# The softmax sums of an attention layer are inverted on the vector engine instead of by a logarithm and an exponential on the scalar engine

## The chip, the cores and the metric

The kernel runs on one core of a Trainium2 chip. The metric is the time of one execution on the device, in microseconds (us), as the median of several executions. The engines are named as in the profile: PE (the tensor engine), DVE (vector), ACT (scalar), POOL (GpSimd) and SP (its queue issues the transfers). PEld is the loading of weights into PE.

## The reference, cut to what matters

Two layers run over 128 independent graphs of 128 nodes with 256 features. The first is a graph attention layer. The second, which the change touches, is multi-head attention (8 heads of 32 features) over the same graphs, whose logits get the logarithm of the clipped adjacency added, then an output projection, a residual and a layer norm:

```
q, k, v = heads of (x @ W.T + b)
logits = einsum('bhqd,bhkd->bhqk', q, k) / sqrt(32)
logits = logits + log(clip(adj, 1e-8))
attn = softmax(logits)                       # exp(logits) / sum(exp(logits))
out = einsum('bhqk,bhkd->bhqd', attn, v)
out = out @ Wo.T + bo
return layer_norm(x + out) * gamma + beta
```

## The kernel before, in words

The 128 graphs are worked in 32 groups of 4 (`Group(0)` to `Group(31)`, T = 32). For the second layer a group is split into two pairs of graphs (p = 0 and 1), so there are 64 pairs. All five engines run an order of work that is written out by hand: `enter()` for the first groups, 28 times `iteration(t)` (t = 6 to 33), and `leave()` for the last. In one iteration the engines hold work of several groups at once: group t-5 and t-4 in attention, t-3 and t-2 in aggregation and projection, t-1 in the first projection. Within an engine instructions run strictly in this order; between engines they are ordered by semaphores.

For one pair the second layer goes like this:

- PE writes the scores of 4 row blocks into the banks `s_ps` (L430). DVE takes 4 maxima of them (`row_max`, L1059) and splits the result in two parts (`split_shifts`, L1066 and L1068). PE transposes that (L436), DVE spreads it (`spread_shiftsT`, L1074), and PE writes the scores again, transposed and shifted (`shifted_scores`, L443 and L449).
- ACT takes the exponential of the 4 banks (`exp_scores`, L758), and POOL multiplies by the clipped adjacency (`mask_probs`, L1372).
- PE's `attend` sums the masked exponentials into the bank `a_ps` (L476, semaphore `summed`) and multiplies them with the values into the bank `o_ps` (L484, semaphore `attended`). Both are 128 partitions by 512 columns in f32.
- ACT's `log_of_sums` (L762) and `invert_sums` (L766) make the inverse of the sums, as exp(-ln(sum)), in `rinv` in SBUF. DVE's `normalise` (L1082) multiplies `o_ps` by it into `OT`.
- ACT rounds `OT` into an upper part (`upper_OT`, L737), DVE subtracts for the lower part (`lower_OT`, L1087), and PE's `project_out` multiplies both with the output weights into `a_ps` again (L501 and L508; it waits for `OT_ready` first and for `OT_split` ahead of L508).
- DVE takes mean and variance of that (`mean_variance`, L1102 and L1106), ACT the inverse deviation, and DVE scales (`scale_rows`, L1126). POOL applies gamma and beta, and SP stores.

PE's next `attend` waits for `scaled_ready` of the pair before. In `iteration(t)` DVE's order is:

```
split_shifts(t-5, 1), make_logits, mean_variance(t-6, 1), spread_shiftsT(t-5, 1), scale_rows(t-6, 1), ...,
make_x1T(t-3, 1), normalise(t-5, 0), row_max x2, lower_OT(t-5, 0), row_max x2, invert_sum0, split_shifts(t-4, 0),
mean_variance(t-5, 0), spread_shiftsT(t-4, 0), scale_rows(t-5, 0), clip_adj, make_x1T(t-2, 0),
normalise(t-5, 1), row_max x3, lower_OT(t-5, 1), row_max
```

`make_x1T` (L1052) waits for PE's aggregation (L389). `invert_sum0` (L1045) takes the reciprocal of 128x4 sums of the first layer with DVE's own reciprocal instruction.

Of the kernel before, what the change touches and what calls it, by code (L numbers as in the profile page):

```python
# [7 lines left out]
B, N, D = 128, 128, 256  # L8
# [3 lines left out]
C = D // P  # L12
# [3 lines left out]
S = 2  # L16
# [54 lines left out]
def gat_then_attention(nc, xT, adj, adjT, fc_w, fc_wT, vectors, qk_b, wT, row_vectors, out):  # L71
    with ExitStack() as ctx:
        def sb(name, *shape):
            return ctx.enter_context(nc.sbuf_tensor(name, [P, *shape], F32))
# [11 lines left out]
        def sem(name):  # L86
            return ctx.enter_context(nc.semaphore(name))
# [39 lines left out]
        shifts = sbr("shifts", R, DK)  # L127
        shiftsT = sbr("shiftsT", S * C, N)
        probs = [sb("probs0", R, S, C, N), sb("probs1", R, S, C, N)]
        log_sums, rinv = sb("log_sums", C, S, N), sb("rinv", C, S, N)  # L130
        OT = sb("OT", C, S, N)
        OT_parts = halves_of("OT", C, S, N)
        stats, mean_var = sb("stats", S, 6), sb("mean_var", S, 2)
# [32 lines left out]
        shiftsT_filled, shiftsT_ready = sem("shiftsT_filled"), sem("shiftsT_ready")  # L166
        sT_filled, exp_ready, probs_ready = sem("sT_filled"), sem("exp_ready"), sem("probs_ready")
        summed, attended = sem("summed"), sem("attended")
        log_sum_ready, rinv_ready = sem("log_sum_ready"), sem("rinv_ready")
        residT_ready = sem("residT_ready")  # L170
        OT_ready, OT_hi_ready, OT_split = sem("OT_ready"), sem("OT_hi_ready"), sem("OT_split")
        y_filled, stats_ready, var_ready = sem("y_filled"), sem("stats_ready"), sem("var_ready")
# [58 lines left out]
        def nth(k, p):  # L231

            return PAIRS * k.n + p
# [457 lines left out]
        def _(act):  # L691
# [65 lines left out]
                    act.wait_ge(sT_filled, nth(k, p) + 1)  # L757
                fn(probs[p][:, r, :, :, :], s_ps[r][:, :], ACT.Exp).then_inc(exp_ready, 1)  # L758

            def log_of_sums(k, p):  # L760
                act.wait_ge(summed, nth(k, p) + 1)
                fn(log_sums[:, :, :, :], a_ps[:, :], ACT.Ln).then_inc(log_sum_ready, 1)  # L762

            def invert_sums(k, p):
                act.wait_ge(log_sum_ready, nth(k, p) + 1)
                fn(rinv[:, :, :, :], log_sums[:, :, :, :], ACT.Exp, scale=-1.0).then_inc(rinv_ready, 1)  # L766

            def inverse_deviation(k, p):

                m = nth(k, p)  # L770
# [5 lines left out]
            def enter():  # L776
                add_out_bias(Group(0), 1)
                upper_xT(Group(2))
                copy_v(Group(0), 1)
                add_out_bias(Group(0), 0)  # L780
                copy_k(Group(0), 1)
                copy_k(Group(0), 0)
                exp_first_layer(Group(1), 0)
                exp_first_layer(Group(1), 1)
                copy_q(Group(0), 1)
                exp_first_layer(Group(1), 2)
                copy_q(Group(0), 0)
                upper_xT(Group(3))
                exp_first_layer(Group(1), 3)
                copy_fp(Group(2), 0)  # L790
                copy_v(Group(0), 0)
                copy_fp(Group(2), 3)
                copy_attenT(Group(1))
                upper_x1T(Group(1))
                add_out_bias(Group(1), 0)
                copy_fp(Group(2), 2)
                copy_fp(Group(3), 3)
                exp_scores(Group(0), 0, 0)
                exp_scores(Group(0), 0, 1)
                copy_fp(Group(2), 1)  # L800
                exp_scores(Group(0), 0, 2)
                exp_scores(Group(0), 0, 3)
                copy_fp(Group(3), 2)
                copy_q(Group(1), 0)
                copy_q(Group(1), 1)
                log_of_sums(Group(0), 0)
                invert_sums(Group(0), 0)
                exp_first_layer(Group(2), 0)
                copy_k(Group(1), 1)
                upper_OT(Group(0), 0)  # L810
                for r in range(3):
                    exp_scores(Group(0), 1, r)
                copy_k(Group(1), 0)
                exp_scores(Group(0), 1, 3)
                exp_first_layer(Group(2), 1)
                exp_first_layer(Group(2), 2)
                add_out_bias(Group(1), 1)
                inverse_deviation(Group(0), 0)
                exp_first_layer(Group(2), 3)
                copy_fp(Group(3), 1)  # L820
                upper_xT(Group(4))
                copy_fp(Group(3), 0)
                copy_v(Group(1), 1)
                log_of_sums(Group(0), 1)
                copy_attenT(Group(2))
                exp_scores(Group(1), 0, 0)
                exp_scores(Group(1), 0, 1)
                invert_sums(Group(0), 1)
                exp_scores(Group(1), 0, 2)
                exp_scores(Group(1), 0, 3)  # L830
                copy_fp(Group(4), 0)
                upper_x1T(Group(2))
                exp_first_layer(Group(3), 0)
                exp_first_layer(Group(3), 1)
                copy_fp(Group(4), 1)
                exp_first_layer(Group(3), 2)
                copy_v(Group(1), 0)
                exp_first_layer(Group(3), 3)
                copy_fp(Group(4), 3)
                copy_fp(Group(4), 2)  # L840
                upper_OT(Group(0), 1)
                copy_k(Group(2), 1)
                copy_attenT(Group(3))
                copy_k(Group(2), 0)
                upper_xT(Group(5))

            def leave():
                inverse_deviation(Group(T - 4), 1)
                copy_q(Group(T - 2), 0)
                copy_q(Group(T - 2), 1)  # L850
                for r in range(R):
                    exp_scores(Group(T - 3), 1, r)
                log_of_sums(Group(T - 3), 0)
                invert_sums(Group(T - 3), 0)
                upper_x1T(Group(T - 1))
                upper_OT(Group(T - 3), 0)
                copy_v(Group(T - 2), 0)
                add_out_bias(Group(T - 2), 1)
                inverse_deviation(Group(T - 3), 0)
                add_out_bias(Group(T - 2), 0)  # L860
                copy_k(Group(T - 1), 1)
                for r in range(R):
                    exp_scores(Group(T - 2), 0, r)
                log_of_sums(Group(T - 3), 1)
                invert_sums(Group(T - 3), 1)
                copy_v(Group(T - 2), 1)
                upper_OT(Group(T - 3), 1)
                copy_k(Group(T - 1), 0)
                inverse_deviation(Group(T - 3), 1)
                copy_q(Group(T - 1), 0)  # L870
                copy_q(Group(T - 1), 1)
                for r in range(R):
                    exp_scores(Group(T - 2), 1, r)
                log_of_sums(Group(T - 2), 0)
                invert_sums(Group(T - 2), 0)
                upper_OT(Group(T - 2), 0)
                add_out_bias(Group(T - 1), 0)
                inverse_deviation(Group(T - 2), 0)
                copy_v(Group(T - 1), 0)
                for r in range(R):  # L880
                    exp_scores(Group(T - 1), 0, r)
                log_of_sums(Group(T - 2), 1)
                invert_sums(Group(T - 2), 1)
                upper_OT(Group(T - 2), 1)
                inverse_deviation(Group(T - 2), 1)
                for r in range(R):
                    exp_scores(Group(T - 1), 1, r)
                log_of_sums(Group(T - 1), 0)
                invert_sums(Group(T - 1), 0)
                copy_v(Group(T - 1), 1)  # L890
                upper_OT(Group(T - 1), 0)
                add_out_bias(Group(T - 1), 1)
                log_of_sums(Group(T - 1), 1)
                invert_sums(Group(T - 1), 1)
                upper_OT(Group(T - 1), 1)
                inverse_deviation(Group(T - 1), 0)
                inverse_deviation(Group(T - 1), 1)

            def iteration(t):
# [5 lines left out]
                if lives(t - 5):  # L905
                    exp_scores(Group(t - 5), 1, 0)
                    exp_scores(Group(t - 5), 1, 1)
                    exp_scores(Group(t - 5), 1, 2)
                    exp_scores(Group(t - 5), 1, 3)
                    log_of_sums(Group(t - 5), 0)  # L910
                    invert_sums(Group(t - 5), 0)
                if lives(t - 2, 1):
                    exp_first_layer(Group(t - 2), 0)
                    exp_first_layer(Group(t - 2), 1)
# [28 lines left out]
                    exp_scores(Group(t - 4), 0, 2)  # L943
                    exp_scores(Group(t - 4), 0, 3)
                if lives(t - 5):
                    log_of_sums(Group(t - 5), 1)
                    invert_sums(Group(t - 5), 1)
                    upper_OT(Group(t - 5), 1)
                if lives(t - 4):
                    copy_v(Group(t - 4), 1)  # L950
# [46 lines left out]
        def _(dve):  # L997
# [77 lines left out]
                                select_col[:, :].unsqueeze(2).to_broadcast([P, S * C, N]), ALU.mult).then_inc(shiftsT_ready, 1)  # L1075

            def normalise(k, p):
                dve.wait_ge(rinv_ready, nth(k, p) + 1)
                dve.wait_ge(attended, nth(k, p) + 1)
                if is_last(k):  # L1080
                    dve.wait_ge(OT_split, nth(k, p))
                v.tensor_tensor(OT[:, :, :, :], o_ps[:, :].rearrange("p (c s n) -> p c s n", c=C, s=S), rinv[:, :, :, :],  # L1082
                                ALU.mult).then_inc(OT_ready, 1)
# [456 lines left out]
```

## Time and profile before

| | |
|---|---|
| median of 3 runs | 911.65 us (911.51 to 913.74) |
| the profiled execution's own time | 914.68 us |
| its span, first to last instruction | 912.8 us |
| PE busy | 888.0 us, 97% |
| DVE busy | 693.8 us, 76% |
| POOL busy | 685.9 us, 75% |
| ACT busy | 610.4 us, 67% |
| mean granted clock of PE | 0.995 |

The busy times are of one profiled execution. An engine's busy share tells how much room it has on average; whether an instruction there delays the kernel is read from the places where another engine waits for it.

### The profile page before, as it was taken

How to read it: one execution, taken by the hardware profiler on the slowest of the kernel's cores; microseconds unless marked ns; L12 is line 12 of the kernel's file. 1: busy time of each engine (PE TensorE's matmuls, PEld its weight loads, DVE VectorE, ACT ScalarE, POOL GpSimd, SP SyncE). 2: the span in 40 equal slices, each digit the busy share in tenths (PEclk: the TensorE clock that was granted, in tenths of full speed). 3: DMA queues.
4: the chain of work that ended last, by engine and by line, in shares of the span. 5: the costliest groups of instructions: out<-in, count | busy, mean ns of one | idle time of the engine just before them, and what ended most of it. 6: DMA issues, size and time to landing. Idle time of an engine off the chain costs nothing.

```text
span 912.8 us, 33393 instructions
## 1 busy us (share of the span) xinstructions
PE 888.0 (97%) x14246; PEld 799.9 (88%) x14246; DVE 693.8 (76%) x1397; ACT 610.4 (67%) x1321; POOL 685.9 (75%) x546
## 2 busy tenths in 40 slices
PE   8899999999999999999999999999999999999976
PEld 7788999989999898999998899999899999887865
DVE  4568778878777867877787787788787778777676
ACT  4565777666677676677766667777667776765543
POOL 2367877787977778887778888777879777777764
PEclk9999999999999999999999999999999999999998
DMA  5102222121222121121212122121112221111011
GB/s 196 48 25 71 71 60 61 59 59 49 71 72 60 51 69 48 60 72 60 71 49 71 44 64 71 60 61 58 53 55 72 71 60 49 37 37 36 25 37 35
DMA packets 33410, 54.31 MB, mean 59 GB/s; under 512 B 2928, under 2 KB 20848, under 8 KB 33264
## 3 DMA queue, kind: packets, MB, share of 16 engines
q1 hardware_dynamic: 33264, 52.19, 18.5%
q8 instruction: 113, 1.85, 0.8%
q14 instruction: 33, 0.27, 0.1%
HBM read 35.40 MB, written 16.78 MB: 57 GB/s over the span
## 4 chain that ended last, share of the span: by engine, by line
PE 91%; DVE 4%; ACT 2%; issue 1%; POOL 1%; DMA 0%; SPq 0%; DVEq 0%; ACTq 0%
PE f_ps L337 39%; PE a_ps L508 9%; PE s_ps L430 7%; PE a_ps L476 7%; PE s_ps L449 6%; PE f_ps L389 6%; PE o_ps L484 6%; PE s_ps L443 3%; PE a_ps L501 3%; PE f_ps L379 1%; PE f_ps L372 1%; DVE neg_max L1059 1%; PE s_ps L436 1%; ACT probs L758 1%; DVE OT_lo L1087 1%
## 5 line engine op out<-in xcount | busy, mean ns | idle before, releaser
L1372 POOL TENSOR_TENSOR probs<-probs,adj_clip 128x512 f32<-128x512 f32 x252 | 335.2, 1347 | 98.6 <-ACT probs L758 98.3
L1059 DVE TENSOR_REDUCE neg_max<-s_ps 128x4 f32<-128x512 f32 x256 | 163.6, 679 | 3.2 <-PE s_ps L430 3.2
L1052 DVE SCALAR_TENSOR_TENSOR x1T<-f_ps,cols,xT_in 128x512 f32<-128x512 f32 x64 | 48.1, 751 | 149.9 <-PE f_ps L389 149.5
L758 ACT ACTIVATE probs<-s_ps 128x512 f32<-128x512 f32 x256 | 132.6, 603 | 30.4 <-PE s_ps L449 27.4
L1384 POOL TENSOR_TENSOR out_gamma<-scaled,rows 128x512 f32<-128x512 f32 x63 | 84.4, 1340 | 27.4 <-DVE scaled L1126 27.4
L1087 DVE TENSOR_TENSOR OT_lo<-OT,OT_hi 128x512 fp32r<-128x512 f32 x64 | 87.8, 1372 | 2.0 <-ACT OT_hi L737 2.0
L1364 POOL TENSOR_TENSOR x1T_lo<-x1T,x1T_hi 128x512 fp32r<-128x512 f32 x62 | 78.0, 1277 | 12.6 <-ACT x1T_hi L726 12.6
L1358 POOL TENSOR_TENSOR atten<-exp,rinv 128x512 f32<-128x512 f32 x32 | 33.4, 1042 | 70.3 <-DVE rinv L1045 70.3
L1393 POOL TENSOR_TENSOR out_sb<-out_gamma,rows 128x512 f32<-128x512 f32 x63 | 82.4, 1307 | 0.2
L772 ACT ACTIVATE log_var<-mean_var,eps_col 128x2 f32<-128x2 f32 x64 | 19.0, 297 | 94.1 <-DVE mean_var L1106 93.2
L1353 POOL TENSOR_TENSOR xT_lo<-xT_in,xT_hi 128x512 fp32r<-128x512 f32 x62 | 79.2, 1297 | 3.7 <-ACT xT_hi L704 3.7
L337 PE MATMUL f_ps<-fcw_hi,xT_hi 128*128 128x258 f32 x256 | 79.9, 312 | 1.4 <-ACT fp L708 1.0
L508 PE MATMUL a_ps<-wo_hi,OT_hi 128*128 128x256 f32 x252 | 76.0, 302 | 3.2 <-DVE OT_lo L1087 3.2
L337 PE MATMUL f_ps<-wv_hi,x1T_hi 128*128 128x256 f32 x256 | 76.1, 297 | 1.3 <-DVE x1T_lo L1295 1.3
L430 PE MATMUL s_ps<-KT,QT 32*128 32x128 f32 x2048 | 75.1, 283 | 1.4 <-ACT probs L758 1.2
L747 ACT ACTIVATE KT<-f_ps,cols 128x512 f32<-128x512 f32 x64 | 44.1, 689 | 47.4 <-PE f_ps L337 47.4
L430 PEld LDWEIGHTS s_ps<-KT,QT 32*128 32x128 f32 x2048 | 63.0, 186 | 14.0 <-issue 13.6
L337 PE MATMUL f_ps<-fcw_lo,xT_hi 128*128 128x258 f32 x256 | 73.6, 287 | 0.0
L337 PE MATMUL f_ps<-fcw_hi,xT_lo 128*128 128x258 f32 x256 | 73.6, 287 | 0.0
L337 PE MATMUL f_ps<-wv_lo,x1T_hi 128*128 128x256 f32 x256 | 72.4, 283 | 0.0
L337 PE MATMUL f_ps<-wv_hi,x1T_lo 128*128 128x256 f32 x256 | 72.3, 282 | 0.0
L476 PE MATMUL a_ps<-probs,ones 128*32 128x128 f32 x2048 | 70.8, 280 | 0.4 <-POOL probs L1372 0.3
(131 smaller groups left out, 2634.2 us busy)
## 6 DMA issues: line engine op xcount, KB each, us to landing
xT_in<-in_xT SPq DMA_DIRECT2D x32, 512.0 KB, 3.6
out<-out_sb SPq DMA_DIRECT2D x63, 256.0 KB, 2.2
adj_in<-in_adj SPq DMA_DIRECT2D x32, 256.0 KB, 2.8
adjT_in<-in_adjT SPq DMA_DIRECT2D x32, 256.0 KB, 3.3
w_in<-in_wT SPq DMA_DIRECT2D x1, 1024.0 KB, 8.3
fcw_nat<-in_fc_w SPq DMA_DIRECT2D x1, 256.0 KB, 2.9
fcw_in<-in_fc_wT SPq DMA_DIRECT2D x1, 256.0 KB, 4.6
rows<-in_row_vectors SPq DMA_DIRECT2D x1, 256.0 KB, 9.7
```

Of the source, the lines that this page charges most:

```text
L337: last = mm(psum, a, b, start=(n == 0), stop=(n == len(steps) - 1))
L430: last = mm(s_ps[r][:, j * N:(j + 1) * N], QT[k.parity][q, o, S * p + s, :], KT[k.parity][q, o, S * p + s, :], start=True, stop=True)
L476: last = mm(a_ps[r * DK:(r + 1) * DK, n], ones[:, :], probs[p][:, r, s, o, :], start=True, stop=True)
L508: last = mm(y_ps[:, s * D:(s + 1) * D], x, w, start=False, stop=(s == S - 1 and n == len(steps) - 1))
L758: fn(probs[p][:, r, :, :, :], s_ps[r][:, :], ACT.Exp).then_inc(exp_ready, 1)
L1059: v.tensor_reduce(neg_max[:, r, :], s_ps[r][:, :].rearrange("p (j n) -> p j n", j=S * C), AX_X, ALU.max, negate=True).then_inc(max_ready, 1)
L1087: v.tensor_tensor(OT_parts[1][:, :, :, :], OT[:, :, :, :], OT_parts[0][:, :, :, :].bitcast(F32), ALU.subtract).then_inc(OT_split, 1)
L1353: g_.tensor_tensor(xT_parts[u.parity][1][:, c, :, :], xT_in[u.third][:, c, :, :], xT_parts[u.parity][0][:, c, :, :].bitcast(F32), ALU.subt ...
L1364: g_.tensor_tensor(x1T_parts[k.parity][1][:, c, :, :], x1T[k.parity][:, c, :, :], x1T_parts[k.parity][0][:, c, :, :].bitcast(F32), ALU.sub ...
L1372: g_.tensor_tensor(probs[p][:, r, :, :, :], probs[p][:, r, :, :, :], adj_clip[:, S * p:S * (p + 1), :].unsqueeze(2).to_broadcast([P, S, C, ...
L1384: g_.tensor_tensor(out_gamma[:, :, :], scaled[:, :, :], gamma_row[:, :].unsqueeze(1).to_broadcast([P, S, D]), ALU.mult).then_inc(gamma_rea ...
L1393: g_.tensor_tensor(out_sb[p][:, :, :], out_gamma[:, :, :], beta_row[:, :].unsqueeze(1).to_broadcast([P, S, D]), ALU.add).then_inc(out_read ...
```

## The change

ACT's two functions and all their calls go. DVE's `normalise` waits for the sums itself, takes their reciprocal from the bank `a_ps` into `rinv` with one instruction of 128 partitions by 512 columns, waits for it, and then multiplies as before. The tile `log_sums` and one semaphore go.

```diff
-            def log_of_sums(k, p):
-                act.wait_ge(summed, nth(k, p) + 1)
-                fn(log_sums[:, :, :, :], a_ps[:, :], ACT.Ln).then_inc(log_sum_ready, 1)
-
-            def invert_sums(k, p):
-                act.wait_ge(log_sum_ready, nth(k, p) + 1)
-                fn(rinv[:, :, :, :], log_sums[:, :, :, :], ACT.Exp, scale=-1.0).then_inc(rinv_ready, 1)
-
...
             def normalise(k, p):
+                dve.wait_ge(summed, nth(k, p) + 1)
+                v.reciprocal(rinv[:, :, :, :], a_ps[:, :].rearrange("p (c s n) -> p c s n", c=C, s=S)).then_inc(rinv_ready, 1)
                 dve.wait_ge(rinv_ready, nth(k, p) + 1)
                 dve.wait_ge(attended, nth(k, p) + 1)
```

## Rows read from the trace of the kernel before

**Rows 1.** The page's first part: busy us, share, instructions of each engine.
```profile
PE 888.0 (97%) x14246; PEld 799.9 (88%) x14246; DVE 693.8 (76%) x1397; ACT 610.4 (67%) x1321; POOL 685.9 (75%) x546
```
**Rows 2.** Stretches: us, busy of PE, PEld, DVE, ACT, POOL; clock, DMA, GB/s.
```profile
440.32:467.19 26.87, 26.87 (x446) 24.35 (x446) 21.35 (x44) 18.94 (x41) 21.61 (x17) 1.00 0.20 61
...
870.00:900.00 30.00, 23.45 (x458) 20.46 (x456) 21.23 (x37) 14.93 (x30) 20.53 (x15) 0.94 0.09 29
```
**Rows 3.** Waits from 94 to 846 us: who for whom, us, times, longest.
```profile
DVE x1T L1052 <- PE f_ps L389: 141.5, 56, 4.5
PEld s_ps L443 <- DVE shiftsT L1074: 9.1, 37, 1.1
```
**Rows 4.** Groups of ACT and DVE by line: busy us, mean ns, idle before.
```profile
L766 ACT ACTIVATE rinv<-log_sums 128x512 f32<-128x512 f32 x64 | 40.5, 633 | 2.0
L762 ACT ACTIVATE log_sums<-a_ps 128x512 f32<-128x512 f32 x64 | 40.1, 627 | 1.2 <-PE a_ps L476 1.2
...
L1059 DVE TENSOR_REDUCE neg_max<-s_ps 128x4 f32<-128x512 f32 x256 | 163.6, 679 | 3.2 <-PE s_ps L430 3.2
```
**Rows 5.** DVE's small instructions, line by line: ns minimum/median/maximum.
```profile
L1045 DVE RECIPROCAL rinv<-sum x32: 158/161/180, 21.9 to 825.3; 128x4 f32<-128x4 f32 x32
...
L1066 DVE TENSOR_REDUCE shifts<-neg_max x64: 161/170/172, 41.9 to 889.8; 128x16 fp32r<-128x16 f32 x64
...
L1068 DVE TENSOR_TENSOR shifts<-neg_max,shifts x64: 174/946/1184, 42.1 to 890.0; 128x16 fp32r<-128x16 f32 x64
...
L1106 DVE BATCH_NORM_AGGREGATE mean_var<-stats x128: 148/181/185, 64.4 to 907.1; 128x2 f32<-128x6 f32 x128
...
L1313 DVE CAST fcw_hi<-o_ps x1: 150/150/150, 8.6 to 8.6; 128x4 fp32r<-128x4 f32 x1
```
**Rows 6.** DVE's order of time in one iteration: start, us, instruction, idle before.
```profile
444.44 0.75 DVE L1052 SCALAR_TENSOR_TENSOR x1T<-f_ps,cols,xT_in 128x512 f32<-128x512 f32 x1 [1.93 <-PE f_ps L389]
445.10 0.68 DVE L1082 TENSOR_TENSOR OT<-o_ps,rinv 128x512 f32<-128x512 f32 x1
...
446.89 1.10 DVE L1087 TENSOR_TENSOR OT_lo<-OT,OT_hi 128x512 fp32r<-128x512 f32 x1
...
449.43 1.00 DVE L1068 TENSOR_TENSOR shifts<-neg_max,shifts 128x16 fp32r<-128x16 f32 x1
...
451.47 0.66 DVE L1074 TENSOR_TENSOR shiftsT<-s_ps,select_col 128x512 fp32r<-128x512 f32 x1
...
456.56 0.75 DVE L1052 SCALAR_TENSOR_TENSOR x1T<-f_ps,cols,xT_in 128x512 f32<-128x512 f32 x1 [3.08 <-PE f_ps L389]
457.23 0.68 DVE L1082 TENSOR_TENSOR OT<-o_ps,rinv 128x512 f32<-128x512 f32 x1
...
459.62 1.78 DVE L1087 TENSOR_TENSOR OT_lo<-OT,OT_hi 128x512 fp32r<-128x512 f32 x1
...
465.99 0.66 DVE L1074 TENSOR_TENSOR shiftsT<-s_ps,select_col 128x512 fp32r<-128x512 f32 x1
```
**Rows 7.** PE's order of time in the same iteration.
```profile
448.75 0.36 PE L508 MATMUL a_ps<-wo_hi,OT_hi 128*128 128x256 f32 x1
...
452.34 0.51 PE L443 MATMUL s_ps<-shiftsT,ones_r 32*128 32x512 f32 x4
...
462.61 0.36 PE L508 MATMUL a_ps<-wo_hi,OT_hi 128*128 128x256 f32 x1
...
467.08 0.51 PE L443 MATMUL s_ps<-shiftsT,ones_r 32*128 32x512 f32 x4
```
**Rows 8.** POOL's order of time in the same iteration.
```profile
444.90 2.55 POOL L1372 TENSOR_TENSOR probs<-probs,adj_clip 128x512 f32<-128x512 f32 x2
449.36 1.04 POOL L1358 TENSOR_TENSOR atten<-exp,rinv 128x512 f32<-128x512 f32 x1 [1.91 <-DVE rinv L1045]
...
459.57 4.22 POOL L1372 TENSOR_TENSOR probs<-probs,adj_clip 128x512 f32<-128x512 f32 x3
```
**Rows 9.** Waits from 846 us to the end, in the same columns.
```profile
DVE OT L1082 <- ACT rinv L766: 7.3, 3, 3.8
```

More of the change, by code:

```diff
@@ L129, in gat_then_attention @@
         probs = [sb("probs0", R, S, C, N), sb("probs1", R, S, C, N)]
-        log_sums, rinv = sb("log_sums", C, S, N), sb("rinv", C, S, N)
+        rinv = sb("rinv", C, S, N)
         OT = sb("OT", C, S, N)
@@ L168, in gat_then_attention @@
         summed, attended = sem("summed"), sem("attended")
-        log_sum_ready, rinv_ready = sem("log_sum_ready"), sem("rinv_ready")
+        rinv_ready = sem("rinv_ready")
         residT_ready = sem("residT_ready")
@@ L805, in enter @@
                 copy_q(Group(1), 1)
-                log_of_sums(Group(0), 0)
-                invert_sums(Group(0), 0)
                 exp_first_layer(Group(2), 0)
@@ L823, in enter @@
                 copy_v(Group(1), 1)
-                log_of_sums(Group(0), 1)
                 copy_attenT(Group(2))
@@ L827, in enter @@
                 exp_scores(Group(1), 0, 1)
-                invert_sums(Group(0), 1)
                 exp_scores(Group(1), 0, 2)
@@ L852, in leave @@
                     exp_scores(Group(T - 3), 1, r)
-                log_of_sums(Group(T - 3), 0)
-                invert_sums(Group(T - 3), 0)
                 upper_x1T(Group(T - 1))
@@ L863, in leave @@
                     exp_scores(Group(T - 2), 0, r)
-                log_of_sums(Group(T - 3), 1)
-                invert_sums(Group(T - 3), 1)
                 copy_v(Group(T - 2), 1)
@@ L873, in leave @@
                     exp_scores(Group(T - 2), 1, r)
-                log_of_sums(Group(T - 2), 0)
-                invert_sums(Group(T - 2), 0)
                 upper_OT(Group(T - 2), 0)
@@ L881, in leave @@
                     exp_scores(Group(T - 1), 0, r)
-                log_of_sums(Group(T - 2), 1)
-                invert_sums(Group(T - 2), 1)
                 upper_OT(Group(T - 2), 1)
@@ L887, in leave @@
                     exp_scores(Group(T - 1), 1, r)
-                log_of_sums(Group(T - 1), 0)
-                invert_sums(Group(T - 1), 0)
                 copy_v(Group(T - 1), 1)
@@ L892, in leave @@
                 add_out_bias(Group(T - 1), 1)
-                log_of_sums(Group(T - 1), 1)
-                invert_sums(Group(T - 1), 1)
                 upper_OT(Group(T - 1), 1)
@@ L909, in iteration @@
                     exp_scores(Group(t - 5), 1, 3)
-                    log_of_sums(Group(t - 5), 0)
-                    invert_sums(Group(t - 5), 0)
                 if lives(t - 2, 1):
@@ L945, in iteration @@
                 if lives(t - 5):
-                    log_of_sums(Group(t - 5), 1)
-                    invert_sums(Group(t - 5), 1)
                     upper_OT(Group(t - 5), 1)
```

## The prediction

> **What bounds the kernel now.** I read the page's busy shares first. PE is busy 97% of the span, DVE 76%, ACT 67% [rows 1]. I then took one iteration of the steady part out of the trace by stretches: it lasts 26.87 us, PE is busy for all of it at clock 1.00, DVE for 21.35 us and ACT for 18.94 us [rows 2]. The iterations repeat to a hundredth of a microsecond, and there are 28 of them, 752 us of the 912.8. So PE's own work is the period. Nothing taken off ACT can shorten it there, since PE has no idle time to give back. What can lengthen it is PE waiting.
>
> The waits tell who could cause that. DVE waits 141.5 us for PE's aggregation between 94 and 846 us, in 56 places, two in each iteration [rows 3]. PE waits for almost nothing, but the largest wait of its weight loads is for DVE's `shiftsT` (L1074), 37 times in that stretch, a quarter of a microsecond each: PE and DVE meet there nearly without slack.
>
> Last I laid DVE's and PE's orders of time side by side [rows 6, 7]. DVE's iteration has two halves. Each begins with `make_x1T`, released by PE (at 444.44 and at 456.56, after 1.93 and 3.08 us idle), then comes `normalise`, then a run of instructions without a gap down to `shiftsT` and `scaled`. DVE's idle 5 us lie ahead of `make_x1T`, and the reciprocal stands behind it. The sums are complete when PE leaves L476, before `make_x1T` starts, but DVE's order forbids using that idle time. So the whole reciprocal lands in the run between PE's aggregation and PE's next deadline.
>
> **The change part by part.** *ACT loses* 64 logarithms and 64 exponentials, 40.1 + 40.5 = 80.6 us busy [rows 4]. In the steady part this is worth nothing: DVE starts `OT` at 445.10, straight behind `make_x1T`, and never waits for ACT there. Near the end DVE does wait for ACT's `rinv`, 7.3 us in three places [rows 9].
>
> *DVE gains* 64 reciprocals of 128x512. The trace has none of that size, so its cost R is bounded. From below: a DVE instruction over 512 columns takes 679 ns [rows 4], and I see no reason for a reciprocal to be quicker, so 0.68 us. From above, without any fixed part: 161 ns for 4 columns [rows 5], times 128, is 20.6 us. What lies between depends on how 161 ns divide into a fixed part and 4 columns. A reduction over 16 columns takes 170 ns and one over 512 takes 679, so an ordinary column costs 509/496 = 1.03 ns. The fixed parts of ordinary small instructions, by rows 5, are then 148 - 6 = 142 ns (aggregate, at its minimum), 150 - 4 = 146 (cast) and 170 - 16 = 154 (reduce). Each ns of fixed part that I subtract too much or too little becomes 128 ns of the large instruction. With 157, 3 ns above the largest of these, the reciprocal costs an ordinary column, R = 0.68 us. With 146 it costs 3.75 ns per column, R = 2.07 us. With 142 it is 4.75 ns, R = 2.57 us. With 128, as far below 142 as the known ones spread (14 ns), it is 8.2 ns, R = 4.33 us. The cast of 4 columns is the nearest instruction in kind, one input and 4 columns, and it is 11 ns shorter than the reciprocal: I read that as columns that cost several steps. I take the middle of 2.57 and 4.33, R = 3.45 us, and keep 0.68 and 4.33 as ends of the range; 20.6 would leave no fixed part at all, where even a 2-to-6-column instruction takes 148 ns, and I leave it out.
>
> The trace's hint is thus 161 ns against 150 for four columns [rows 5]. The Trainium skill (VectorE: DVE Perf Modes, "First, the fixed hardware budget") says that the reciprocal is an iterative divide with a repeat count of 8; if that means eight passes a column, it speaks against this change and would give the 4.33 us end; a pipelined chain would give 0.68 us. No row here has 512 columns of it.
>
> *First half of the iteration.* `OT` must wait for the reciprocal, so it comes R + 0.03 = 3.48 us later. `lower_OT` took 1.10 us where 0.68 is its time alone, because POOL was at work until 447.45 [rows 6, 8]; that late it finds POOL idle and gets 0.42 us back. `OT_lo` ends at 447.99 + 3.48 - 0.42 = 451.05, where PE wanted it at 448.75 [rows 7]: PE stalls 2.3 us. `shiftsT` ended at 452.13 and now ends at 452.13 + 3.06 = 455.19. PE takes it 0.04 us later, against 452.34 before: 2.9 us later in all, of which 2.3 are the stall already counted. First half: 2.9 us.
>
> *Second half.* The run is the same, anchored on PE's aggregation. `lower_OT` waited 1.10 us there for POOL [rows 6, 8], and POOL's row of three masks still stands in its way; I give back about 0.5 us of the wait. `OT_lo` ends at 461.40 + 3.0, against PE's 462.61: a stall of 1.8. `shiftsT` ended at 466.65, 0.4 us ahead of PE's L443 at 467.08. A shift of about 3.1 us leaves 2.7 us. Second half: 2.7 us.
>
> *Who waits behind.* POOL's atten (L1358), gamma and x1T_lo, and PE's next `attend` (by `scaled_ready`), move with DVE and have over half a microsecond more slack than `shiftsT`. DVE's busy time becomes 21.35 + 6.9 = 28.3 us in a period of 26.87 + 5.6 = 32.5 us, so DVE isn't full; the order, not the sum, sets the time.
>
> *The sum.* 28 iterations x 5.6 = 157 us. The two pairs of `enter` at about 2.5 us each give 5. The six pairs of `leave`: where DVE had waited for ACT, ACT's 1.3 us and the idle time are replaced, so two cost about 0.9 each; the other four cost 2.4 to 3.5; together 14 us. Total 157 + 5 + 14 = 176 us. The profiled execution would span 912.8 + 176 = 1089 us, and take 1.9 more. Its own 914.68 is 3.0 above the median of 911.65, so the median should be 911.65 + 176 = 1088 us.
>
> **The rivals.**
>
> *A. The reciprocal costs one ordinary column per column* (R = 0.68 + 0.03). For it: 161 ns is the same as the minimum of the 16-column reduction [rows 5]. Against it: 11 ns more than the cast. First half: `lower_OT` would start at 447.60, behind POOL's masks, and be late by 0.29 only; L1068 still waits for POOL's atten; `shiftsT` ends at 452.42, and PE starts L443 about 0.15 us late. Second half: `lower_OT` stays inside the wait for POOL that it had, and nothing is late. 28 x 0.15 to 0.25 = 4 to 7 us, less some 2 us at the end: 911.65 + 3.5 = 915 us. It decides from R below about 0.9 us. Chance 0.30, of which a bit over half is slower by more than 0.3%.
>
> *B. It ends on the other side.* As A, but L1068, which took 1.00 us [rows 6] where its quickest takes 0.17 [rows 5], keeps its end time, since it ends when POOL's instruction does. Then `shiftsT` is not late at all, and only the end of the kernel counts, where three waits for `rinv` of 7.3 us [rows 9] shrink, some 3 us on the path: 909 us. It needs R under 0.7 us and POOL's atten not moved by the late `invert_sum0`, which stands behind the reciprocal; that speaks against it. Chance 0.05.
>
> *C. Eight steps a column*, R = 4.33 us. Each of 64 pairs costs 0.88 us more than in my forecast: 1088 + 56 = 1144 us. For and against as above. The Trainium skill's repeat count, quoted above, would be this case. Chance 0.12.
>
> *D. PE's clock falls in the stalls.* Between 870 and 900 us PE was busy 23.45 of 30 us, and the mean clock there is 0.94, against 1.00 in the steady part [rows 2]. In my forecast PE is busy 26.87 of 32.5 us, 83% against 78%. At 0.94, PE's 26.87 us take 1.7 us more, 28 times: 48 us, so 1136 us. Against it: only part of the slowdown lies outside the stalls. Chance 0.08.
>
> **How the numbers follow.** Forecast, R between 2 and 4 us and a clock near full: 0.45. For R = 2.07 the same sum gives 5.6 - 2 x 1.38 = 2.84 us a period and about 1000 us in all; for 4 us it gives 1123. The range goes from 912, to take in most of rival A, to 1123; outside remain B, C and D, and a little of A, about 2 in 10 with their overlap. Slower by over 0.3%: 0.45 + 0.12 + 0.08 + 0.17 of A = 0.82. Within 0.3% (2.7 us, about what this kernel's measurement can tell from no change): 0.12. Faster: 0.06.
>
> **What would show it.** In the changed kernel's groups, RECIPROCAL 128x512 x64 with its mean is the first thing: 3.45 us is mine, 0.68 is A, 4.33 is C. The iteration should last 32.5 us. PE's waits should name DVE OT_lo ahead of `project_out` (some 2 us, 56 times) and `shiftsT` ahead of L443 (0.6 to 0.9 us). ACT should be busy 80 us less, with `log_sums` gone. The clock row shows D. The prediction is wrong if R is under 1 us, or if DVE's idle time ahead of `make_x1T` vanishes, which would mean that DVE itself had become the bound.

## The result, and the profile after

The changed kernel takes 1135.2 us (1133.9 to 1136.9), the kernel before 912.7: a ratio of 1.2435, interval 1.2415 to 1.2454. The forecast was 1088 us with a range of 912 to 1123. The direction held, and so did DVE's lateness as the main part of the cost, but the time lies 12 us above the range.

The page of the changed kernel: span, then busy us (share) and instructions of each engine, then granted clock of PE in tenths for 40 slices.

```profile
span 1133.6 us, 33329 instructions
...
PE 976.1 (86%) x14246; PEld 863.9 (76%) x14246; DVE 842.9 (74%) x1461; ACT 526.7 (46%) x1193; POOL 672.3 (59%) x546
...
PEclk9999998898998999899898899898998998998898
...
L1051 DVE RECIPROCAL rinv<-a_ps 128x512 f32<-128x512 f32 x64 | 214.2, 3347 | 4.1 <-PE a_ps L476 4.1
L737 ACT ACTIVATE OT_hi<-OT 128x512 fp32r<-128x512 f32 x64 | 40.3, 630 | 314.3 <-DVE OT L1056 314.3
```

Three things are new against [rows 1, 4]. The reciprocal costs 3347 ns. PE's 14246 matmuls are the same, yet they are busy 976.1 us instead of 888.0. And the clock is no longer full all along. The span grew by 220.8 us; split by PE that is 88.1 us more busy and 132.7 us more idle. This is bookkeeping and no cause yet: slow matmuls can lie where PE would have stalled anyway.

DVE's order of time in one iteration (start, us, instruction, idle before), to be laid beside [rows 6]:

```profile
575.76 0.75 DVE L1024 SCALAR_TENSOR_TENSOR x1T<-f_ps,cols,xT_in 128x512 f32<-128x512 f32 x1 [2.18 <-PE f_ps L389]
576.43 3.35 DVE L1051 RECIPROCAL rinv<-a_ps 128x512 f32<-128x512 f32 x1
579.81 0.69 DVE L1056 TENSOR_TENSOR OT<-o_ps,rinv 128x512 f32<-128x512 f32 x1
...
581.61 0.68 DVE L1061 TENSOR_TENSOR OT_lo<-OT,OT_hi 128x512 fp32r<-128x512 f32 x1
...
585.67 0.66 DVE L1046 TENSOR_TENSOR shiftsT<-s_ps,select_col 128x512 fp32r<-128x512 f32 x1
...
590.60 0.75 DVE L1024 SCALAR_TENSOR_TENSOR x1T<-f_ps,cols,xT_in 128x512 f32<-128x512 f32 x1 [2.93 <-PE f_ps L389]
...
609.12 0.75 DVE L1024 SCALAR_TENSOR_TENSOR x1T<-f_ps,cols,xT_in 128x512 f32<-128x512 f32 x1 [2.17 <-PE f_ps L389]
```

The first half, from one `x1T` to the next, lasts 14.84 us where it was 12.12; `OT_lo` ends 6.53 us behind the start of `x1T` instead of 3.55. The idle time ahead of `x1T` is still there. The iteration lasts 33.36 us here; over the steady part most iterations are 33.35 or about 34.8 us, 34.1 on average, where before each was 26.87 [rows 2]. In the longer ones the first half lasts 16.25 us.

PE's waits between 94 and 1060 us, with their releasers:

```profile
PEld f_ps L337 <- ACT fp L708: 68.9, 27, 2.6
PEld f_ps L337 <- ACT V L752: 64.9, 28, 2.3
...
PEld s_ps L443 <- DVE shiftsT L1046: 8.1, 28, 1.1
...
PEld a_ps L508 <- DVE OT_lo L1061: 1.3, 1, 1.3
```

PE's large waits are for ACT's copies of `fp` and `V`, not for DVE's `OT_lo`, which the prediction had named. In PE's order of time these are two stalls in the iteration above; the last four lines belong to `project_out` behind the second one:

```profile
581.49 0.39 PE L337 MATMUL f_ps<-fcw_hi,xT_hi 128*128 128x258 f32 x1 [2.35 <-ACT fp L708]
...
596.54 0.50 PE L337 MATMUL f_ps<-x1T_hi,wk_hi 128*128 128x512 f32 x1 [1.89 <-ACT V L752]
...
600.41 0.41 PE L508 MATMUL a_ps<-wo_hi,OT_hi 128*128 128x256 f32 x1
600.62 0.41 PE L508 MATMUL a_ps<-wo_lo,OT_hi 128*128 128x256 f32 x1
...
601.57 0.28 PE L508 MATMUL a_ps<-wo_hi,OT_hi 128*128 128x256 f32 x1
601.69 0.28 PE L508 MATMUL a_ps<-wo_lo,OT_hi 128*128 128x256 f32 x1
```

The clock in stretches of the same kernel (columns as in [rows 2]):

```profile
591.00:596.00 5.00, 3.65 (x42) 2.93 (x34) 4.97 (x5) 0.62 (x2) 5.00 (x5) 1.00 0.16 52
598.00:601.20 3.20, 3.20 (x16) 3.14 (x15) 2.33 (x9) 1.63 (x2) 1.19 (x1) 0.50 0.02 5
```

Behind a stretch in which PE was idle for 1.4 of 5 us, the clock is at 0.50, the 1.2 GHz level, in a stretch in which PE has no idle time at all. The matmuls of `project_out` start 0.21 us apart there (600.41, 600.62), and 0.12 us apart once the clock is back (601.57, 601.69), which is their distance in the kernel before. Over the whole span the clock fell 48 times, for some 178 us together. At half rate that costs PE 89 us of work, about the 88.1 us by which its busy time grew.

### The profile page after: what moved, and what is told of

It reads as the page before. It is cut to its first block, busy times and chain, and to the rows that moved or that the text cites. A ratio compares the mean times of both kernels' runs of the same rounds, so it can differ in the third digit from the quotient of the medians.

```text
span 1133.6 us, 33329 instructions
## 1 busy us (share of the span) xinstructions
PE 976.1 (86%) x14246; PEld 863.9 (76%) x14246; DVE 842.9 (74%) x1461; ACT 526.7 (46%) x1193; POOL 672.3 (59%) x546
## 4 chain that ended last, share of the span: by engine, by line
PE 58%; DVE 32%; issue 6%; ACT 3%; POOL 1%; ACTq 0%; DVEq 0%; POOLq 0%
PE f_ps L337 19%; DVE rinv L1051 19%; PE a_ps L508 8%; PE a_ps L476 6%; PE f_ps L389 5%; PE s_ps L449 5%; PE o_ps L484 5%; DVE OT L1056 4%; DVE neg_max L1031 3%; PE a_ps L501 3%; PE s_ps L443 3%; PE f_ps L372 2%; ACT V L752 2%; DVE stats L1076 1%; DVE shifts L1040 1%
## 5 line engine op out<-in xcount | busy, mean ns | idle before, releaser
L1346 POOL TENSOR_TENSOR probs<-probs,adj_clip 128x512 f32<-128x512 f32 x252 | 321.8, 1294 | 141.2 <-ACT probs L758 141.2
L1051 DVE RECIPROCAL rinv<-a_ps 128x512 f32<-128x512 f32 x64 | 214.2, 3347 | 4.1 <-PE a_ps L476 4.1
L737 ACT ACTIVATE OT_hi<-OT 128x512 fp32r<-128x512 f32 x64 | 40.3, 630 | 314.3 <-DVE OT L1056 314.3
L337 PEld LDWEIGHTS f_ps<-fcw_hi,xT_hi 128*128 128x128 f32 x256 | 51.3, 200 | 74.8 <-ACT fp L708 70.6
L337 PE MATMUL f_ps<-x1T_hi,wk_hi 128*128 128x512 f32 x128 | 58.7, 458 | 52.9 <-ACT V L752 52.9
L508 PE MATMUL a_ps<-wo_hi,OT_hi 128*128 128x256 f32 x252 | 88.3, 350 | 6.9 <-DVE OT_lo L1061 6.9
L1076 DVE BATCH_NORM_STATS2 stats<-a_ps 128x6 f32<-128x256 f32 x126 | 47.9, 422 | 50.4 <-PE a_ps L508 50.4
L508 PE MATMUL a_ps<-wo_lo,OT_hi 128*128 128x256 f32 x252 | 78.7, 312 | 0.0
L337 PEld LDWEIGHTS f_ps<-x1T_hi,wk_hi 128*128 128x128 f32 x128 | 25.8, 201 | 68.6 <-ACT V L752 64.9
L508 PE MATMUL a_ps<-wo_hi,OT_lo 128*128 128x256 f32 x252 | 77.3, 307 | 0.0
```

The costliest lines, as they stand in the source:

```text
L337: last = mm(psum, a, b, start=(n == 0), stop=(n == len(steps) - 1))
L508: last = mm(y_ps[:, s * D:(s + 1) * D], x, w, start=False, stop=(s == S - 1 and n == len(steps) - 1))
L1051: v.reciprocal(rinv[:, :, :, :], a_ps[:, :].rearrange("p (c s n) -> p c s n", c=C, s=S)).then_inc(rinv_ready, 1)
L1346: g_.tensor_tensor(probs[p][:, r, :, :, :], probs[p][:, r, :, :, :], adj_clip[:, S * p:S * (p + 1), :].unsqueeze(2).to_broadcast([P, S, C, ...
```

## The experiments

The time of before beside them was 912.5 to 914.0 us. All ratios are to it.

**Size of the inversion at its place.** Four kernels from the changed one.

```diff
no_inverse:  -  dve.wait_ge(summed, ...) ; v.reciprocal(rinv, a_ps) ; dve.wait_ge(rinv_ready, ...)
             +  v.memset(rinv, 1.0)            # once, at the start
recip128:    -  v.reciprocal(rinv[:, :, :, :], a_ps[:, :])
             +  v.reciprocal(rinv[:, 0, 0, :], a_ps[:, 0:128])
             +  v.memset(rinv, 1.0)            # once, at the start; in recip256 too
recip256:    +  v.reciprocal(rinv[:, 0, :, :], a_ps[:, 0:256])
copy512:     +  v.tensor_copy(rinv[:, :, :, :], a_ps[:, :])
```

> The changed kernel without any inversion: neither the reciprocal nor logarithm and exponential; the factor is a constant 1, so the normalisation of the softmax is left out. Theory (PE's own work is the period, what ACT loses is worth nothing in the steady part): an iteration of 26.9 us as before, 908 to 912 us in all, the few us at the end. Rival (the 80 us that ACT loses are worth something): under 900 us.

> The reciprocal over 128 of the 512 columns, the others keep a constant 1 (three quarters of the inversion left out). By the line through 161 ns at 4 and 3347 ns at 512 columns it costs 0.94 us. Theory (there is slack between DVE and PE, which a short reciprocal nearly fits into): 920 to 932 us, clock 0.99 or more. Rival (each us of reciprocal costs the same): 912 plus 222 x 0.28 = 974 us.

> The reciprocal over 256 of the 512 columns (half of the inversion left out), 1.74 us by the same line. Theory (two stalls of 1.0 to 1.3 us in an iteration, and a clock that stays full or nearly so): 970 to 990 us. Rival (each us costs the same): 1028 us. If the clock falls here as well (0.95 or less), the part that the clock plays does not need long stalls.

> The reciprocal replaced by a copy of the same 512 columns of the sums' bank at the same place (no inversion; the output is multiplied by the sums). It has the cost that rival A gave the reciprocal, some 0.68 us. The prediction's sum for that: 913 to 920 us. Rival (each us of work at this place costs the same): 958 us.

Measured:

| kernel | ns at the place | time, us | ratio, interval | iteration, us | clock |
|---|---|---|---|---|---|
| no_inverse | 0 | 912.7 | 0.9998 (0.9983 to 1.0013) | 26.87 | 0.995 |
| copy512 | 680 | 922.1 | 1.0097 (1.0069 to 1.0126) | 26.93 | 0.995 |
| recip128 | 948 | 930.5 | 1.0187 (1.0132 to 1.0242) | 27.20 | 0.998 |
| recip256 | 1748 | 967.4 | 1.0601 (1.0578 to 1.0624) | 28.59 | 0.995 |
| changed kernel | 3347 | 1135.2 | 1.2435 (1.2415 to 1.2454) | 34.1 (mean) | 0.922 |

The iteration is the usual one of the profiled execution; in copy512 and in recip128 two iterations were 2.3 us longer, in no_inverse one was 2.1. The first row settles what ACT's 80 us were worth: nothing that the interval (1.5 us either way) can tell, not even at the end. The others bend: 0.68 us at this place costs 9 us in all, 1.75 us costs 55, 3.35 us costs 222. From 1748 to 3347 ns the iteration grows by 5.5 us for two times 1.6 us of DVE time, which is more than all of the added time could give (3.2 us) if it were handed on in full. Something comes on top there, and only in that row is the clock lower. The copy ran at 922 us, above the 913 to 920 expected for it and the 915 of rival A's working. The usual iteration isn't where that comes from: 28 x 0.06 = 1.7 us is less than the 4 to 7 us that rival A had for it. The rest lies in the two longer iterations and at the ends. recip256 came out just under its expected 970.

**The clock.** PE repeats work ahead of its stalls: each pair's values are computed twice into the same bank before that bank is handed over. The control does the same in the kernel before.

```diff
+                for _ in range(2 if twice else 1):
                     for s in range(S):
                         last = split_mm(bank[:, s * D:(s + 1) * D], ...)
...
-                    values(Group(t - 4), 0)
+                    values(Group(t - 4), 0, twice=True)      # and the same for pair 1
```

> The changed kernel, but in the 28 iterations PE computes each pair's values V twice into the same bank ahead of its stalls: 56 x 12 matmuls more, some 80 us of work at full clock. Theory (the clock falls because PE stalls, and each fall costs time): the mean clock rises from 0.92 to 0.98 or more and the time falls by 40 to 75 us, to 1060 to 1095 us, with more work done. Rival 1 (the clock's falls are absorbed in the stalls): 1130 to 1140 us. Rival 2 (the work simply adds): over 1180 us.

> The same double computation of V in the kernel before, which has no stalls to put it in: about 912 + 56 x 1.44 = 993 us. It shows what the work costs where it is not hidden.

Measured: 1073.4 us (ratio 1.1761, 1.1744 to 1.1779), 62 us less than the changed kernel with 672 matmuls more; clock 0.986. The control takes 992.0 us (1.0874, 1.0858 to 1.0890): there the same work costs 80 us. The stretch from 200 to 800 us of the changed kernel, and then of this one:

```profile
200.00:800.00 600.00, 524.47 (x7789) 466.54 (x7785) 453.09 (x786) 284.81 (x651) 373.20 (x301) 0.92 0.16 48
```
```profile
200.00:800.00 600.00, 572.10 (x8799) 512.16 (x8797) 484.26 (x853) 306.74 (x702) 399.32 (x321) 1.00 0.17 51
```

With most of the stalls filled the clock is full in that stretch, more of the kernel's work passes in it (DVE 853 instructions against 786), and the iterations last 31.8 us. Extra work cannot save time by itself (in the control it costs 80 us), which makes the falls of the clock a cause of their own, worth at least the 62 us. What is left, 31.8 - 26.9 = 4.9 us an iteration, is what DVE's lateness costs at full clock, at most: some of the doubled work may be in it. The halves of this iteration are 14.85 and 16.93 us; in the changed kernel the second is 18.52, and 3.2 us at half rate (598.00 to 601.20) are worth 1.6 us. Rival D's mechanism, a lower clock that lengthens the kernel, is shown. The Trainium skill (TensorE: Matmul & The Clock Gate, "Part 1: The HAM clock gate") says that the throttled state is the default and that activity releases it. This case's runs agree: extra work on PE, useless in itself, took the clock from 0.92 to 1.00 in that stretch.

**ACT's queue.** In the changed kernel `upper_OT` waits for `OT`, and the copies of `fp0`, `V0` and `V1`, whose sources PE has filled by then, stand behind it in ACT's order.

```diff
-                    upper_OT(Group(t - 5), 0)
                     copy_fp(Group(t - 1), 0)
...
                     copy_v(Group(t - 4), 0)
+                    upper_OT(Group(t - 5), 0)
...
-                    upper_OT(Group(t - 5), 1)
                     copy_v(Group(t - 4), 1)
                     copy_k(Group(t - 3), 1)
+                    upper_OT(Group(t - 5), 1)
```

> The changed kernel with ACT's order altered in the iterations: the rounding of OT (which waits for the reciprocal) stands behind the copies of fp0 and V0, and of V1 and K1. Theory (PE's waits for ACT's copies, 2.4 and 1.9 us, are DVE's lateness handed on by ACT's queue; without them PE meets the same lateness at the output projection): 0 to 45 us less, 1090 to 1135 us. Rival (ACT's queue is a cause of its own): the two waits go and nothing takes their place, 1010 us or less.

Measured: 1083.9 us (1.1879, 1.1860 to 1.1898), 51 us less, clock 0.967, a little more than expected. PE's waits from 94 to 1000 us now read:

```profile
PEld a_ps L508 <- DVE OT_lo L1062: 74.5, 56, 1.6
PE a_ps L508 <- DVE OT_lo L1062: 61.2, 56, 1.4
```

The waits for ACT's copies are gone, and the one for `OT_lo`, which the prediction had named, stands in their place, 56 times. So ACT handed DVE's lateness on, earlier than PE would have met it, and that made PE's gap longer in one piece: 2.35 and 1.89 us, where the longest is 1.4 now. From 200 to 800 us the clock is at 0.98 now, against 0.92:

```profile
200.00:800.00 600.00, 531.81 (x8205) 464.52 (x8203) 518.80 (x835) 310.22 (x691) 400.94 (x319) 0.98 0.17 51
```

> The altered order of ACT, and V computed twice. Theory (alone the one gave 51 us and the other 62, and both act through PE's stalls and the clock; with ACT's order altered the stalls that the double V fills are gone, so its work adds): 1070 to 1130 us, not below 1060. Rival (two independent causes): 1135 - 51 - 62 = 1022 us.

Measured for the two edits together: 1059.4 us (1.1601, 1.1575 to 1.1627), clock 0.989, each iteration 31.3 us. Alone they gave 51 and 62 us; together 76, not 113. They act on the same stalls, as expected, though the time came out slightly under the lower limit I had set for it. The double work no longer cost what I had thought.

**The place of the reciprocal.**

```diff
+                    invert(Group(t - 5), 0)               # the reciprocal alone
                     make_x1T(Group(t - 3), 1)
-                    normalise(Group(t - 5), 0)
+                    normalise(Group(t - 5), 0, inverted=True)    # and the same for pair 1
```

> The changed kernel with the reciprocal moved ahead of make_x1T in DVE's order in the iterations, so that it can use DVE's idle time of 2.2 and 2.9 us there. Theory (the cost is the part of the reciprocal that lies behind PE's aggregation): up to 5 us less an iteration and most of the clock back, 950 to 1010 us. Rival (DVE's amount of work, or what waits for x1T, sets the time): over 1080 us.

Measured: 974.1 us (1.0693, 1.0651 to 1.0734), clock 0.984. One edit of order takes back 161 of the 222 us. DVE's order of time:

```profile
505.94 3.36 DVE L1051 RECIPROCAL rinv<-a_ps 128x512 f32<-128x512 f32 x1 [1.18 <-PE a_ps L476]
509.21 0.65 DVE L1024 SCALAR_TENSOR_TENSOR x1T<-f_ps,cols,xT_in 128x512 f32<-128x512 f32 x1
...
520.96 3.36 DVE L1051 RECIPROCAL rinv<-a_ps 128x512 f32<-128x512 f32 x1
524.23 0.65 DVE L1024 SCALAR_TENSOR_TENSOR x1T<-f_ps,cols,xT_in 128x512 f32<-128x512 f32 x1
```

At 505.94 the reciprocal starts when PE leaves L476, in what had been idle time; at 520.96 it starts straight behind DVE's other work. An iteration is 27.9 us long, and DVE's only wait in it is 1.2 us. DVE is busy for 26.08 us of it and PE for 27.53: both are now nearly full. Of the 54 us by which this span is longer than before, the 28 iterations of one more us are 29; most of the rest is at the two ends, where `enter` and `leave` keep the late place.

> The early reciprocal and the altered order of ACT together. Theory (what the early reciprocal leaves, 62 us, is the rest of DVE's lateness, handed on in part by ACT's queue): 935 to 970 us, still above the kernel before. Rival (the two act on the same stalls, and the order of ACT adds nothing once the reciprocal is early): 970 to 978 us.

Measured: 1050.4 us (1.1498, 1.1469 to 1.1527), 76 us more than the early reciprocal alone. Both of my expectations failed. The iteration lasts 31.1 us, and the clock isn't the reason: from 503.40 to 534.53 it is 1.00, though PE is busy for only 28.14 of these 31.13 us. DVE waits where it didn't:

```profile
510.25 0.69 DVE L1066 TENSOR_TENSOR OT_lo<-OT,OT_hi 128x512 fp32r<-128x512 f32 x1 [1.15 <-ACT OT_hi L737]
...
524.58 0.94 DVE L1066 TENSOR_TENSOR OT_lo<-OT,OT_hi 128x512 fp32r<-128x512 f32 x1 [0.75 <-ACT OT_hi L737]
```

PE in turn waits for DVE's `x1T`, from 94 to 860 us:

```profile
PE f_ps L337 <- DVE x1T L1025: 36.3, 25, 1.5
```

ACT's later `upper_OT` leaves DVE idle for 1.9 us an iteration, and DVE has no idle time left to pay it from. Some of the rest is in DVE's instructions that got longer (27.55 us busy against 26.08 in an iteration). I haven't separated how the 3.2 us an iteration divide beyond that. An edit that gained 51 us while PE stalled lost 76 where DVE was nearly full.

**The reciprocal by itself.** Six of them from SBUF to SBUF, one after the other, at the start of the changed kernel.

```diff
+            for trial, cols in enumerate((4, 16, 64, 128, 256, 512)):
+                v.reciprocal(rflat[:, 0:cols], wflat[:, 0:cols]).then_inc(trial_done, 1)
+                dve.wait_ge(trial_done, trial + 1)
```

> The changed kernel with six reciprocals from SBUF to SBUF at its start, over 4, 16, 64, 128, 256 and 512 columns. Theory (6.27 ns a column and 136 ns fixed, from 161 ns at 4 and 3347 at 512): 161, 236, 537, 938, 1741, 3346 ns. Rival (the slow columns belong to PSUM or to long instructions): 512 columns from SBUF well under 3 us, or a bend in the line.

Measured (columns as in the page's groups):

```profile
L1317 DVE RECIPROCAL rinv<-w_in 128x512 f32<-128x512 f32 x1 | 3.4, 3353 | 0.0
L1317 DVE RECIPROCAL rinv<-w_in 128x256 f32<-128x256 f32 x1 | 1.8, 1753 | 0.0
L1317 DVE RECIPROCAL rinv<-w_in 128x128 f32<-128x128 f32 x1 | 1.0, 952 | 0.0
L1317 DVE RECIPROCAL rinv<-w_in 128x64 f32<-128x64 f32 x1 | 0.6, 553 | 0.0
L1317 DVE RECIPROCAL rinv<-w_in 128x16 f32<-128x16 f32 x1 | 0.3, 253 | 0.0
L1317 DVE RECIPROCAL rinv<-w_in 128x4 f32<-128x4 f32 x1 | 0.2, 180 | 0.0
```

A straight line: (3353 - 253)/496 = 6.25 ns a column and 153 ns fixed. The source in PSUM changes nothing (3347). At 4 and 16 columns they are 19 and 17 ns above what I had expected from the 161 ns row. That row was misread: its median of 161 comes from instructions issued straight behind another one. In the kernel before, the two that DVE started after a wait (at 21.95 and 39.27 us) took 0.18 us, the row's maximum of 180 [rows 5], and that is what stands here.

## Why the prediction was wrong

*The cost R* was right in size, 3.45 against 3.35, but its working wasn't: the fixed part is 153 ns, as in the ordinary reduction of [rows 5], and not 135. Two errors cancelled, a fixed part too small and a 4-column time too short by 19 ns, and 3.45 was the middle of two guesses, so the good size was luck. 180 - 153 would have given 6.75 ns a column. Taking the median of a row whose maximum was the clean case was the slip. The Trainium skill's repeat count of 8 (VectorE: DVE Perf Modes, "First, the fixed hardware budget") had two readings in the prediction, eight passes a column or a pipelined chain. Neither is what the runs show: a column costs 6.25/1.03 = 6 ordinary columns. Rivals A and C are out.

*That ACT's relief is worth nothing* held exactly (no_inverse, 0.9998). The few us that I gave to the end in A and B, and in what I expected of no_inverse (908 to 912 us, measured 912.7), weren't there.

*The size of the lateness* came out a little smaller than predicted, at full clock. First half: 2.9 us predicted, 2.72 measured (14.84 - 12.12, with the clock at 1.00). Second half: 2.7 predicted; it can't be read at full clock in the changed kernel, but with PE's stalls filled it is 2.2 (16.93 - 14.75). The edges: 5 + 14 = 19 us predicted. 28 iterations of 34.1 in place of 26.9 are some 202 us of the span's 221, which leaves 19.

*The step that failed* is the sum's term for the clock: "a clock near full", with a chance of 0.08 for rival D. At full clock the 28 iterations would have cost at most 28 x 4.9 = 138 us more (157 predicted). The falls of the clock cost at least another 28 x 2.3 = 64. I had set D aside with the argument that "only part of the slowdown lies outside the stalls". Most of it does: of the 89 us that the lower clock costs PE, at least those 64 lengthened the iterations, because the clock is low in the work behind the stall, as the stretch from 598 us shows.

The price that I had worked out for D, 48 us, was of the right order. With it the sum would have been 1136 us, but that would have been luck in part: the clock's term is then at least 16 us too small and the lateness at least 19 too large. Nor is one price per share of idle time what the runs show. PE's work at full clock, 26.87 us, is 79% of the changed kernel's iteration of 34.1 us, 83% with ACT's order altered (32.2 us on average) and 86% in `both` (31.1 us), and from 200 to 800 us the clocks are 0.92, 0.98 and 1.00. The forecast had 83% too, and D gave it 0.94. Longer single stalls go with the lowest clock as well: 2.35 and 1.89 us in the changed kernel, at most 1.5 in the other two. No run separates the two, so what exactly makes the clock fall stays open.

*Who waits behind* also failed, without changing the sum much. I followed DVE's dependents, POOL and PE, but not the queue of ACT behind `upper_OT`. Two copies that PE needs stand there. PE's stall so came about one or two projections earlier and in longer pieces than at `OT_lo`. In the kernel before, ACT's `OT_hi` could be seen waiting for DVE already, from 94 to 846 us:

```profile
ACT OT_hi L737 <- DVE OT L1082: 26.5, 28, 1.9
```

That this queue fed the clock's falls is what act_order suggests (0.922 to 0.967) and doesn't prove, as the stalls became shorter too.

*Busy shares.* DVE's 214 us of reciprocals raised its busy time by 149 only. Instructions that had ended only when POOL's did got shorter: `OT_lo` from 87.8 to 53.2 us in all, `q_eff` from 37.2 to 7.7. I had counted 0.42 and 0.5 us of that in an iteration.

No version tried beats the kernel before. Leaving the inversion out altogether gives 912.7 us, so with the rest of the kernel as it is no cheaper way to invert the sums could have.

## What to carry to other kernels

Where PE's work is the period, ask of each added instruction how much of it lies behind PE's last release and ahead of PE's next deadline; moved into the engine's idle time in the 28 iterations, the same 3.35 us cost 62 us instead of 222. Follow the queue of every engine that waits for the late result, not only the result's readers. And if the forecast has PE idle in each iteration, put the lower clock in the work that follows into the sum as a term of its own. No run here gives one price for it, so give it a range, and test it by filling the stalls.

## What the runs showed of the hardware

- DVE's reciprocal costs 6.25 ns a column plus 153 ns, from SBUF and from PSUM alike (3353 and 3347 ns for 512 columns), six times an ordinary column.
- PE's clock fell to the 1.2 GHz level again and again with PE 86% busy, and stayed full over 600 us with most of its stalls filled by repeated work; 672 extra matmuls made the changed kernel 62 us faster.
- DVE's reciprocal over 4 columns reads mostly 158 to 161 ns straight behind another instruction in the kernel before (168 in the changed one), and 180 ns after a wait. I hadn't expected a row's own duration to depend on that.
